# A two-layer gated cross-attention kernel: the last stage's order of work is shifted, with the second half of the feed-forward product a slot later

## The edit

In PE's slot s the 24 scores of s now stand together, and the transposes of `y3` of s-1 behind them. The second half of the feed-forward product and the low-rank products, with the transposes of `low`, are those of batch s-2. Half 0 of batch s-1 comes last, and each gating product stands behind the feed-forward product that uses the same stationary part of `y3T`. `y3T` becomes two tiles, of even and odd batches. On DVE the softmax comes first, then the low part of `y3T`, the bias and result (of s-2), the attention's sum and layer norm, and last the gate of s-1. ACT's exponential of the gate is last in its slot. POOL does the third chunk of `natural_low` right behind `prob_trailing`, and the other two, as before, once `y3` is there. SP stores the result a slot later. The attention's first pass waits for the high parts of the natural-order context, the second for the low ones. In slot 1 half 0 of batch 0 is done ahead of the attention. The core of the diff, with PE's last:

```diff
@@ GpSimd @@
                     if later(s):
                         prob_trailing(pool, s)
+                        if not (isinstance(s, int) and s == 1):
+                            natural_low(pool, p, s, range(2, 3))
...
                         pool.wait_ge(y3_ready, s + 1)
-                        natural_low(pool, 1 - p, s + 1)
+                        natural_low(pool, 1 - p, s + 1, range(2))
@@ VectorE, slot @@
+                    if later(s):
+                        softmax_head(dve, j, p, s)
+                        softmax_tail(dve, s)
                     if inside(s - 1, B):
                         dve.wait_ge(y3T_hi, s)
...
-                    if later(s):
-                        softmax_head(dve, j, p, s)
-                    if inside(s - 1, B):
-                        gate_head(s - 1)
-                    if later(s):
-                        softmax_tail(dve, s)
-                    if inside(s - 1, B):
-                        gate_tail(s - 1)
...
+                    if later(s):
+                        dve.wait_ge(x3b_ready, s)
+                        attention_added(dve, p, s)
+                    if inside(s - 1, B):
+                        gate_head(s - 1)
+                        gate_tail(s - 1)
@@ TensorE, ffn @@
+                            if h == 0:
+                                last = mm(ag_ps[0:Q, 0:AG], y3T[q][:, a, k, :], wag_p[:, b, k, :],
+                                          start=(n == 0 and k == 0), stop=(n == 2 and k == KD - 1))
+                    if h == 0 and passes[-1] == 2:
+                        last.then_inc(ag_done, 1)
@@ TensorE, slot @@
                     if later(s):
                         scores_begun(pe, j, p, s)
                         scores_ended(pe, p)
                     if inside(s - 1, B):
+                        rows_turned(s - 1)
+                    if first:
+                        pe.wait_ge(y3T_hi, 1)
+                        pe.wait_ge(t32_ready, 2 * TILES)
+                        pe.wait_ge(small_ready, 2)
+                        ffn(0, 0, 0, (0, 1))
+                    if inside(s - 2, B):
+                        ffn(s - 2, p, 1, (0, 1))
+                        if not isinstance(s, int) or s <= B:
+                            pe.wait_ge(y3T_lo, s)
+                        low_turned(s - 2)
+                        ffn(s - 2, p, 1, (2,), range(KD // 2))
                     if later(s):
+                        pe.wait_ge(y3T_lo, s)
                         probs_turned(pe, s)
+                    if inside(s - 2, B):
+                        ffn(s - 2, p, 1, (2,), range(KD // 2, KD))
+                        low_rank(s - 2)
+                    if first:
+                        ffn(0, 0, 0, (2,))
                     if later(s):
                         attend1(pe, s)
+                    if inside(s - 1, B) and not first:
+                        pe.wait_ge(y3T_hi, s)
+                        ffn(s - 1, 1 - p, 0, (0, 1, 2))
```

More of the change, by code:

```diff
@@ L1848, in attend1 @@
                 else:
[L1849 removed]
+                    pe.wait_ge(cn_hi, 3 * s)
                 pe.wait_ge(pT_ready, 6 * (s + 1))
@@ L1946, in _, with splits @@
                 c_scalar(act)
+                def splits(p, s, chunks):
+                    if later(s) and inside(s + 1, B):
+                        if chunks[0] == 0:
+                            act.wait_ge(scored1, s)
+                        for k in chunks:
+                            split_high(act, 1 - p, s + 1 + B, k)
                 def slot(j, p, s):
-                    if inside(s - 1, B):
-                        act.wait_ge(y3tr, s)
-                        act.activation(y3T[:, 0, :, :].rearrange("p (h k) r -> p h k r", h=2), y3_ps,
-                                       ACT.Copy).then_inc(y3T_hi, 1)
                     if later(s):
@@ L2082, in low_rank, with rows_turned @@
                            start=False, stop=True).then_inc(ffn_done, 1)
+                def rows_turned(t):
+                    pe.wait_ge(y3_ready, t + 1)
+                    if inside(t - 1, B):
+                        pe.wait_ge(pT_ready, 6 * (t + 1))
+                    if inside(t - 2, B):
+                        pe.wait_ge(lowT_ready, t - 1)
+                    for k in range(KD):
+                        last = pe.transpose(y3_ps[:, k // 4, k % 4, :], y3[:, k * P:(k + 1) * P], ident32[0:Q, 0:Q])
+                    last.then_inc(y3tr, 1)
@@ L2084, in slot @@
                 def slot(j, p, s):
+                    first = isinstance(s, int) and s == 1
                     if later(s):
                         scores_begun(pe, j, p, s)
[L2087 to L2094 removed]
@@ L2095, in slot @@
-                    if later(s):
                         scores_ended(pe, p)
                     if inside(s - 1, B):
-                        pe.wait_ge(y3T_hi, s)
-                        wait(pe, low_lo, s - 1)
-                        if isinstance(s, int) and s == 1:
-                            pe.wait_ge(t32_ready, 2 * TILES)
-                            pe.wait_ge(small_ready, 2)
-                        for n, (a, b) in enumerate(PASSES):
-                            if n == 2:
-                                pe.wait_ge(y3T_lo, s)
-                            for k in range(KD):
-                                last = mm(ag_ps[0:Q, 0:AG], y3T[:, a, k, :], wag_p[:, b, k, :],
-                                          start=(n == 0 and k == 0), stop=(n == 2 and k == KD - 1))
-                        last.then_inc(ag_done, 1)
-                        ffn(s - 1, 0, (0, 1))
+                        rows_turned(s - 1)
```

104 lines of the change are left out of this document (49 added, 55 removed).

## The program it belongs to

```python
x = x + tanh(g_xattn[0]) * L0_xattn(layernorm(x), ctx)      # 16 heads, 4 groups
x = x + tanh(g_ffn[0])   * L0_ffn(layernorm(x))             # 4-bit weights, scales of blocks of 16
x = x + tanh(g_xattn[1]) * L1_xattn(layernorm(x), ctx)
x = x + tanh(g_ffn[1])   * L1_ffn(layernorm(x))

def L1_xattn(text, feat):                                   # one head
    Q = text @ Wq.T + bq;  K = feat @ Wk.T + bk
    attn = softmax(Q @ K.T / sqrt(1024))
    return attn @ feat

def L1_ffn(h):                                              # RANKS = 8, 16, 32, 64
    out = h @ W.T + b
    probs = softmax(h @ gate_w.T + gate_b)                  # 4 numbers per row
    weight, sel = top_k(probs, 1);  weight = weight / sum(weight)
    low = stack([h @ A[:r].T @ B[:, :r].T for r in RANKS])
    return out + weight * low[sel]
```

## Baseline

| | |
|---|---|
| median of 3 runs | 1918.85 us (1914.95 to 1918.99) |
| the profiled execution, its own time | 1917.62 us |
| its span | 1915.8 us |
| mean granted clock | 0.996 |
| PE busy | 1883.7 us, 98% |
| VectorE, ScalarE, GpSimd busy | 1162.1, 735.3, 723.6 us |

### Its profile

One profiled execution on the slowest core, in us unless ns is written; L12 is line 12 of the kernel. 1 busy time (PEld: TensorE's weight loads), 2 busy tenths in 40 slices (PEclk: granted clock), 3 DMA queues, 4 the chain that ended last, 5 costly groups with the idle time before them and its releaser, 6 DMA issues.

```text
span 1915.8 us, 36623 instructions
## 1 busy us (share of the span) xinstructions
PE 1883.7 (98%) x13646; PEld 1241.7 (65%) x13646; DVE 1162.1 (61%) x2460; ACT 735.3 (38%) x1528; POOL 723.6 (38%) x719
## 2 busy tenths in 40 slices
PE   8999999999999999999999999999999999999998
PEld 3478888886556555555655547676666676666665
DVE  5745555535777777777778864434343445556554
ACT  5421111223565565656556531111111334444441
POOL 0000000212666665666666430101010247666672
PEclk9999999999999999999999999999999999999999
DMA  7435444534323343222235353333333686566661
GB/s 240 146 104 144 127 129 126 146 118 92 72 70 72 74 101 91 68 72 70 69 79 139 96 154 113 117 108 107 109 106 107 180 276 189 189 199 214 206 209 38
DMA packets 342045, 242.83 MB, mean 127 GB/s; under 512 B 272718, under 2 KB 309582, under 8 KB 337452
## 3 DMA queue, kind: packets, MB, share of 16 engines
q1 hardware_dynamic: 314812, 228.70, 41.8%
q10 hardware_dynamic: 27120, 12.60, 2.4%
HBM read 177.01 MB, written 57.94 MB: 123 GB/s over the span
## 4 chain that ended last, share of the span: by engine, by line
PE 86%; ACT 3%; DVE 2%; DMA 2%; issue 1%; POOL 0%; SPq 0%; DVEq 0%; ACTq 0%
PE a_pr L751 14%; PE b_kv_ps L1151 9%; PE c_x_ps L1628 9%; PE b_kv_ps L1155 9%; PE d_f_ps L2070 9%; PE b_o_ps L1197 7%; PE c_t_ps L1649 7%; PE d_a_ps L1855 3%; PE a_pr L747 3%; PE b_s_ps L1170 3%; PE c_f_ps L1682 3%; PE b_s_ps L1183 2%; PE b_s_ps L1181 2%; PE d_s_ps L1823 2%; DMA t_scratch<-c_tT 1%; DVE d_y3T L2025 1%
## 5 line engine op out<-in xcount | busy, mean ns | idle before, releaser
L941 POOL TENSOR_TENSOR b_probT<-b_exp,b_probT 128x448 f16<-128x448 f32 (+2 forms) x256 | 261.7, 1034 | 272.2 <-ACT b_probT L993 270.5
L503 POOL TENSOR_TENSOR cT<-ctx_raw,cT 128x375 f16<-128x375 f32 x256 | 219.6, 889 | 99.6 <-ACT cT L498 98.6
L1155 PE MATMUL b_kv_ps<-wkv_p,cT 128*128 128x384 f16 (+1 forms) x1152 | 226.6, 325 | 0.0
L1151 PE MATMUL b_kv_ps<-cT,wkv_p 128*128 128x375 f16 x1152 | 223.0, 322 | 1.1 <-DVE b_kT L1051 1.1
L751 PE MATMUL a_pr<-a_yT,proj_q_p 128*128 128x256 f16 x2016 | 221.2, 273 | 0.0
L751 PEld LDWEIGHTS a_pr<-a_yT,proj_q_p 128*128 128x128 f16 x2016 | 197.3, 98 | 23.6
L1197 PE MATMUL b_o_ps<-b_probT,b_v 128*128 128x448 f16 (+5 forms) x768 | 186.4, 352 | 0.0
L2070 PE MATMUL d_f_ps<-wo_early,d_y3T 128*112 128x512 f16 x768 | 176.2, 383 | 0.0
L1155 PEld LDWEIGHTS b_kv_ps<-wkv_p,cT 128*128 128x128 f16 (+1 forms) x1152 | 126.1, 109 | 76.8
L991 ACT ACTIVATE b_exp<-b_s_ps 128x448 f32<-128x448 f32 (+2 forms) x256 | 139.2, 544 | 80.4 <-PE b_s_ps L1183 70.1
L1151 PEld LDWEIGHTS b_kv_ps<-cT,wkv_p 128*128 128x128 f16 x1152 | 111.9, 97 | 87.7 <-DVE b_kT L1051 1.5
(11 more groups left out here) (215 smaller groups left out, 3065.3 us busy)
## 6 DMA issues: line engine op xcount, KB each, us to landing
ctx_raw<-in_ctx_t SPq DMA_DIRECT2D x32, 1500.0 KB, 7.8
d_cn_raw<-in_ctx_nat SPq DMA_DIRECT2D x32, 512.0 KB
b_qT<-qk_scratch SPq DMA_DIRECT2D x32, 336.0 KB, 4.4
o_scratch<-b_o SPq DMA_DIRECT2D x128, 84.0 KB, 1.9
qk_scratch<-a_heads SPq DMA_DIRECT2D x70, 144.0 KB, 2.1
d_cn_raw<-in_ctx_nat SPq DMA_DIRECT2D x16, 476.0 KB
x_scratch<-c_x SPq DMA_DIRECT2D x14, 512.5 KB, 3.6
tiles_in<-in_x SPq DMA_DIRECT2D x14, 512.0 KB, 4.7
```

The lines of the kernel that those rows point to most:

```text
L503: pool.tensor_tensor(cT[:, p, 1, k, 0:S], ctx_raw[:, k, :], cT[:, p, 0, k, 0:S], ALU.subtract).then_inc(split_lo, 1)
L941: pool.tensor_tensor(pT[0:m, c, 1, :], ex[0:m, c, :], pT[0:m, c, 0, :], ALU.subtract).then_inc(p_lo, 1)
L1151: last = mm(kv_ps[:, k % 2, 0:S], wkv_p[:, w, d, k * P:(k + 1) * P], cT[:, p, u, d, 0:S], start=(r == 0), stop=(r == BLOCK - 1))
L1155: last = mm(kv_ps[0:n, k % 2, 0:KW], cT[:, p, u, d, a:a + n], wkv_p[:, w, d, KW:2 * KW], start=(r == 0), stop=(r == BLOCK - 1))
```

## A guess before measuring

PE, busy 98%, bounded the kernel; afterwards DVE's chain would. Removed 7.2, added 23.35: net + 16.1 on 1917.62 gives 1933.7, with the median's 1.2 1934.9, taken as 1934.5 us; range 1929 to 1940, 8 in 10 within 1921 to 1942.

## Measured

The kernel now needs 1.0% more time.

The changed kernel takes 1938.24 us, the median of four runs (1935.76 to 1939.31), against 1918.49 us for the kernel before on the same chips: a ratio of 1.0105, 95% interval 1.0088 to 1.0123, slower by 19.75 us. The forecast was 1934.5.

The account below looks back on a forecast made before the run.

Parts of the forecast that it names:

- The lock: DVE's gate product, SBUF to SBUF, begun beside POOL's `natural_low`, waits for that instruction's end; 0.23 us when alone.
- the cycle: DVE's chain sets slots 3 to 15 at 22.40 us against 21.51 of PE work: 0.89 stop each, 11.6 together.
- Slot 2: PE stops 0.45 and 6.2 us, then loses 1.7 to a slow clock: 8.35 added.
- The loop's register work: Part left open in ten loop slots, 0.05 us each, 0.5 together; estimated between 0 and 0.21 per slot.
- Slot 1: `y3T`'s high part stands behind the softmax's exponential, 0.7 us added.
- Not held against the cycle: POOL's 8 splits, counted at nothing: they end 1.0 us ahead of need; if late, they delay `y3`.
- The gate is not held: Rival: both gate products take 0.23 beside POOL, no cycle stop; about 1920 us, down to 1915; chance 0.11.
- one of the two: Rival: one gate product is held, or not for long; stops about 0.2 per slot, 1923 us; chance 0.10.
- The clock falls in every slot: Rival: half clock behind each 0.89 stop in 13 slots adds 22 us, giving 1956; chance 0.05.
- The pairing: Gating products paired with feed-forward products on PE still each need an array pass; counted at nothing.

Follow-up runs that it names:

- second kernel of the last series: Changed kernel with gate and probabilities in PSUM, one-SBUF-operand maximum, slot 1's gate early and `y3T` parts ahead of the softmax's exponential: 1915.28 us, ratio 0.9987.
- the first: Changed kernel with gate and probabilities in PSUM, maximum reading one SBUF operand, batch 0's gate ahead of slot 1's attention sum: 1917.20 us, ratio 0.9994.
- three pieces: Changed kernel with all three of POOL's `natural_low` instructions behind `y3`, none behind the probabilities' low part: 1983.74 us, ratio 1.0347.
- short pieces: Changed kernel with POOL's two `natural_low` instructions behind `y3` cut from 1024 columns to 8, output not the reference's: 1917.23 us, ratio 0.9994.

## Afterwards

### Why the prediction came out, point by point

- **The lock and the cycle: right.** The forecast was that L1987's successor comes in the second piece and is held to its end; it is (1.58 to 1.68 in the loop), and form and company each free it. The cycle of 22.40 was met where the sum's terms are the only ones: 22.32 in slot 3, 22.43 in odd slots of the loop with DVE written out. The terms agree too, and not only their sum: from A, the start of DVE's second attention sum at 1609.14, L2000 ends at A + 8.37 (forecast 8.26), `y3T`'s low part at A + 15.09 (15.22), and the next A is 22.33 later. By the rule of the Trainium skill's page "SBUF — State Buffer", section "Who interferes with whom", a VectorE instruction with two SBUF inputs contends as well with a GpSimd instruction that reads SBUF, and one with at most one SBUF input, outside the two-port modes, does not; the maximum agrees (0.63 beside the piece with two SBUF operands, 0.166 with one).
- **Slot 2: right in place and in the stop's size, the clock's part too small.** A stop of 5.81 where 6.2 was worked out, L2000 held to the first piece's end (1.94) and L2008 to the second's (1.52), and the clock at 0.50 behind it. It stayed there for 5.2 us of PE's work, to about 1604.7, and cost 2.5 instead of 1.7: from the transposes of `low` to the slot's end PE took 15.87, against 13.38 in slot 3.
- **The loop's register work: mis-sized.** The term was 10 x 0.05 = 0.5, the loop gave 2.9 more. The prediction looked for it on PE and not on DVE, whose chain had become the path. With DVE's slots written out 2.7 us go, 0.24 to 0.53 in each even slot and about 0.1 in each odd one.
- **Slot 1: the order right, a transfer and the clock behind it left out.** The forecast was 0.7, the profiles have 3.0. ACT's last copy of the stage before waits there for a transfer, `y3T`'s high part stands behind that copy, and PE waits for it. Before, and in the changed kernel:

```profile
1568.15 1.06 ACT L1509 ACTIVATE c_tT<-c_t 128x1024 f16<-128x1024 f32 x1 [6.74 <-DMA t_scratch<-c_tT]
...
1570.06 2.33 PE L2107 MATMUL d_ag_ps<-d_wag_p,d_y3T 128*112 128x68 f16 x24 [3.09 <-ACT d_y3T L1951]
...
1568.84 1.06 ACT L1509 ACTIVATE c_tT<-c_t 128x1024 f16<-128x1024 f32 x1 [7.96 <-DMA t_scratch<-c_tT]
...
1571.31 0.67 PE L2086 MATMUL d_f_ps<-wo_early,d_y3T 128*112 128x512 f16 x1 [4.87 <-ACT d_y3T L1967]
```

From the copy's start to PE's next product it is 1.91 before and 2.47 in the changed kernel, so the order costs 0.56. The second kernel of the last series, with the order of before in slot 1, has 1.91 again, and the first has 2.47. The copy itself began 5.93 behind the slot's start before and 7.16 in the changed kernel, 1.23 later; over the twelve traces it lies between 4.12 and 7.20 and does not go by the order, which points to scatter between executions. The rest is the clock behind the stop, at 0.50 for 6.1 us of PE's work here and for 3.4 before, about 1.3 more lost. Together that is 3.1.
- **Not held against the cycle: right, with a wrong margin.** POOL's splits were to end 1.0 ahead of the root's operand. They ended at 1702.14 in slot 6, 0.04 ahead of it, as the bias sum and POOL hold each other (the splits take 7.75 instead of 6.68, L1801 3.30 instead of 1.22). It cost nothing, by luck.
- **The rivals.** "The gate is not held" and "one of the two" fell with L2000's median of 1.67. "The clock falls in every slot" fell as well: behind stops of 0.7 to 1.4 it stayed at 1.00. With three pieces, and stops of 2.0 to 3.4, it came true in part. When the clock falls is not settled by a stop's length: behind stops of 2.81 it stayed at 1.00 in slot 2 with short pieces and fell to 0.50 in slot 7 with three pieces, and the stop of 1.0 in slot 17 before was followed by 0.50.
- **The pairing: right at nothing,** 6.40 against 6.42. By the Trainium skill's page "TensorE: Matmul & The Clock Gate", section "LDWEIGHTS (loading the stationary operand)", a block of 24 would take 2.2 us, an estimate from its 93 ns; the trace has 1.22, and the measurement decides.

### What to carry to other kernels

Before an instruction chain is moved, look at what the neighbour engine does in the place it moves to: a median far above the minimum for one form, ending together with another engine's instruction, is the sign of a lock, and it costs by what stands behind the held instruction. Once another engine's chain sets the pace, its loop overhead, its holdings and its order are on the path, and they have to be priced there. Operands in PSUM freed the held product here (0.23 in all slots), and one SBUF operand instead of two freed the maximum (0.166), at no cost of work.

### What the runs showed of the hardware that was not expected

- A sum with two SBUF operands (L1801) did not get its turn between POOL's eight splits, which follow each other at once: 7.78 us instead of 1.22 with three pieces. Beside a single piece of 2.13 it took 3.30.
- As one instruction is freed, the lock takes the next in the chain. With the gate in PSUM the product takes 0.23, but behind it the maximum takes 0.63 in the loop instead of 0.17, and in slot 2 the product on 112x3 numbers takes 1.97 instead of 0.21. With the first gate early the softmax's cast takes 2.17 instead of 0.36.
